# Retention and expert-choice MoE on one core: a third pair buffer for the gelu results, and a later, moved index transpose

## The chip, the cores and the metric

The kernel runs on one core of a Trainium2 chip. The metric is the device time of one execution, in microseconds (us). A core has five engines with an instruction queue each: TensorE (PE; its weight loads are shown as PEld), VectorE (DVE), ScalarE (ACT), GpSimd (POOL) and SyncE (SP). Each works its queue in order; across engines they wait on semaphores. SBUF is the on-chip memory, PSUM holds the matmul results in banks.

## The reference, cut to what matters

```
h = concat([patch_embed(x), txt], axis=1)          # B=32 samples, S=196+128=324 tokens, D=256
h = h + retention(layernorm(h))                    # 8 heads of 32, decay mask, groupnorm, gate, W2

def _L0_ffn_ref(x, gate_w, w1, w2):                # x = layernorm(h)
    k = int(2.0 * t / 8)                           # 81 tokens for each expert of a sample
    probs = softmax(einsum('ntd,ed->nte', x, gate_w))
    g, m = top_k(probs.transpose(0, 2, 1), k)      # each expert chooses its tokens
    xin = x[batch_idx, m]
    h = gelu(einsum('nekd,edf->nekf', xin, w1))    # 8 experts, hidden 1024
    h = einsum('nekf,efd->nekd', h, w2)
    return zeros.at[batch_idx, m].add(g[..., None] * h)
h = h + _L0_ffn_ref(layernorm(h))
```

## The kernel before

**Two streams, one written order.** The 32 samples ("images") are taken in nine groups of 2, 4, 4, 4, 4, 4, 4, 4 and 2. While the attention of one group's images runs, the eight experts of the group before it are worked on all samples of that group at once (n = 81 columns for each sample, 324 in a group of four). `attention_steps()` writes the attention stream, `expert_steps()` the expert stream, and `plan()` merges them by hand-set gaps and costs into one list of steps. Every engine walks this same list and issues its part of each step, so the list sets the order on all five queues.

**An image.** Its steps are ("attn", i, 0) to ("attn", i, 12): 0 embeds image i (PE, 24 matmuls), "norm1" and 1 normalise and turn it (DVE `xh`, PE L669, `turn(xh, pa, 0)` into banks 0 and 1 of `pa`), 2 to 4 project it, 5 and 6 make scores, 7 is the retention (ACT then copies it to `rT`), 8 the value rows and their norm (`rn`, in the buffer `sq`), 9 turns them back (`turn(rn, pa, 2)`, PE L669 again, banks 2 and 3) after which DVE makes `oT` (L1279), 10 is the output product (`mix`, PE L785, banks 2 and 3), "post" and "norm2" add, 11 writes `xhl` (POOL L1534) to DRAM, 12 the routing product, from which DVE makes `near` (L1292).

**The choice.** DVE finds the 81 best tokens of each expert and sample in 11 rounds ("choose": three instructions each), and "topk" writes them to `pack` (L1377). The step "index" has three parts: PE turns `pack` into PSUM (L868, `turn_index`), DVE copies that to `idx` (L1390), and POOL issues eight indirect DMAs (L1559, `fetch`) that gather the rows of the group's first two experts to `xg`; PE's `gather` (L882) turns those into `xin`. A group g is steady, `calm(g)`, for g = 1 to 6: there "index" of group g stands in the image of the next group with s = 1 (its second), between steps 8 and 9, and the experts of group g start at ("attn", i, 12) of that image.

**An expert.** `first` (PE L902, "mm1") makes eight slices f of the hidden layer, each six matmuls, in alternate banks of `pf`. ACT puts the gelu of each into `h1f` (L1041), which holds two pairs of slices:

```
act.wait_ge(m_1, m + 1)
if m >= 4:
    act.wait_ge(c_hl, m // 2 - 1)
act.activation(h1f[:, m // 2 % 2, m % 2, 0:n], pf[:, m % 2, 0:n], ACT.Gelu, ...)
```

Each pair is split into a high and a low fp16 part, `hidden`: the high part by ACT (L1049), or DVE (L1414) for one pair in four; the low part always by DVE (L1418, `split`, it counts `c_hl`). So a gelu waits until DVE has split the pair two before its own, and PE's slice f waits for the gelu of slice f - 2 (`c_gelu`). `second` (PE L924, "mm2") is the second product; `back` (PE L935) turns its result, ACT weighs it into `y` (L1069), and POOL adds it to the output by indirect DMAs (L1574), which wait for `c_y` and for the ones before them to land (`d_scat`).

Of the kernel before, what the change touches and what calls it, by code (L numbers as in the profile page):

```python
# [26 lines left out]
ACT = mybir.ActivationFunctionType  # L27
# [3 lines left out]
P = 128  # L31
# [6 lines left out]
S = NPATCH + NTXT  # L38
D = 256
DH = D // P  # L40
# [4 lines left out]
NE, FF = 8, 1024  # L45
FO = FF // P
CAP = 2 * S // NE
PAD = CAP + 1
SIZES = (2, 4, 4, 4, 4, 4, 4, 4, 2)
NG = len(SIZES)  # L50
# [4 lines left out]
SL = G * CAP  # L55
# [21 lines left out]
NR = 5  # L77
PASSES = ((0, 0), (1, 0), (0, 1))
DVE_PAIRS = (3,)
ACT_PAIRS = FO // 2 - len(DVE_PAIRS)  # L80


# [51 lines left out]
def calm(g):  # L134

    return 0 < g and g + 1 < NG and SIZES[g + 1] > 2
# [16 lines left out]
def attention_steps():  # L153

    left, front = {}, []

    def put(gap, step, i=None, where=None):
        front.append((gap, step))  # L160
        if where is not None:
            choose(i, where)

    def choose(i, where):
        g, n = rounds_behind(i, where, left)
        for _ in range(n):
            left[g] = left.get(g, ROUNDS) - 1
            front.append((0, ("choose", g, ROUNDS - 1 - left[g])))
            if not left[g]:
                front.append((0, ("topk", g)))  # L170

    put(0, ("attn", 0, 0))
    put(0, ("norm1", 0))
    for p in (1, 2, 3, 4):
        put(GAP[p], ("attn", 0, p))
    for i in range(B):
        g, s = GROUP[i]
        more = i + 1 < B
        for p in (5, 6, 7):
            put(GAP[p], ("attn", i, p))  # L180
        if g and s == 0:
            put(0, ("turnp", g - 1))
            put(0, ("choose", g - 1, -1))
        choose(i, "mask")
        put(GAP[8], ("attn", i, 8), i, 8)
        if more:
            put(0, ("attn", i + 1, 0))
        if s == 1 and calm(g - 1):
            put(0, ("index", g - 1))
        put(GAP[9], ("attn", i, 9))  # L190
        if more:
            put(0, ("norm1", i + 1))
        put(GAP[10], ("attn", i, 10), i, 10)
        if more:
            put(GAP[1], ("attn", i + 1, 1), i, 1)
            put(GAP[2], ("attn", i + 1, 2), i, 2)
        put(0, ("post", i), i, "post")
        if more:
            put(GAP[3], ("attn", i + 1, 3))
        put(0, ("norm2", i), i, "norm2")  # L200
        if more:
            put(GAP[4], ("attn", i + 1, 4), i, 4)
        elif g:
            choose(i, 4)
        put(GAP[11], ("attn", i, 11))
        if g and s == 0 and not calm(g - 1):
            put(0, ("index", g - 1))
        put(GAP[12], ("attn", i, 12))
        if i + 1 == FIRST[g + 1]:
            put(0, ("soft", g))  # L210
    g = NG - 1
    put(GAP_ROUTE, ("turnp", g))
    put(0, ("choose", g, -1))
    for r in range(ROUNDS):
        put(GAP_ROUND, ("choose", g, r))
    put(0, ("topk", g))
    put(0, ("index", g))
    put(GAP_REST, ("rest",))
    return front
# [124 lines left out]
def build(nc, x, txt, We, be, pos, Wq, Wk, Wv, W1, W2, gnw, gnb, gate, w1, w2, const, out):  # L344
    ctx = ExitStack()
    with ctx:
        def sb(name, shape, dt=F32):
            return ctx.enter_context(nc.sbuf_tensor(name, shape, dt))
# [49 lines left out]
        qT = sb("qT", [P, DH, S])  # L398
        kT = sb("kT", [P, DH, S])
        kt = sb("kt", [P, 2, D])  # L400
        rT = sb("rT", [P, DH, S])
        s2 = sb("s2", [P, DH, S])
        s2b = s2
        sbd = sb("sbd", [P, DH, 2, P])
# [42 lines left out]
        xin = sb("xin", [P, 2, DH, 2, SL], F16)  # L447
        wr = sb("wr", [P, 2, 2, 2, WH], F16)
        yT = sb("yT", [P, DH, SL])
        h1f = sb("h1f", [P, 2, 2, SL])  # L450
        h1 = sb("h1", [P, 2, 2, FO, SL], F16)
        raw3 = sb("raw3", [P, 3, WH])

# [33 lines left out]
        pf = ctx.enter_context(nc.psum_tensor("pf", [P, 4, 512], F32))  # L487

        turned = pf[:, 0:2, 0:G * PAD].bitcast(F16).rearrange("p b (k s n) -> p b k s n", k=2, s=G)

        def taken(e, hf):

# [53 lines left out]
        with nc.Block(no_gpsimd_drain=True) as block:  # L546
# [106 lines left out]
            def _(pe):  # L653
# [158 lines left out]
                def attention(i, p):  # L812
                    if p == 0:
                        if i == 0:
                            fold_weights()
                        embed(i)
                    elif p == 1:
                        pe.wait_ge(c_xh, i + 1)
                        turn(xh, pa, 0).then_inc(M_XT, 1)
                        if i == 0:  # L820
                            turn_output_weights()
                    elif p == 2:
                        project_q(i)
                    elif p == 3:
                        gated(i)
                        if i == 0:
                            fold_gate()
                    elif p == 4:
                        state(i)
                        if i == 0:  # L830
                            route_near(0)
                    elif p == 5:
                        pe.wait_ge(c_state, 2 * i + 1)
                        pe.wait_ge(c_near, i + 1)
                        scores(0, 0)
                        scores(1, 1).then_inc(M_SA, 1)
                    elif p == 6:
                        pe.wait_ge(c_scA, i + 1)
                        scores(2, 0).then_inc(M_SB, 1)
                    elif p == 7:  # L840
                        retain(i)
                    elif p == 8:
                        rows(i)
                    elif p == 9:
                        pe.wait_ge(c_rn, 2 * i + 2)
                        turn(rn, pa, 2).then_inc(M_RT, 1)
                    elif p == 10:
                        mix(i)
                    elif p == 12 and i + 1 < B:
                        route_near(i + 1)  # L850
# [9 lines left out]
                def turn_index(g):  # L860

                    pe.wait_ge(c_pick, g + 1)
                    if calm(g):
                        pe.wait_ge(c_rn, 2 * FIRST[g + 1] + 4)
                    else:
                        pe.wait_ge(c_far, min(FIRST[g + 1] + 1, B))
                    n = NE * SIZES[g]
                    pe.transpose(pa[0:CAP, 3, C_IDX:C_IDX + n], pack[0:n, :, 0], ident[0:n, 0:n]).then_inc(m_iT, 1)  # L868

                def gather(e, hf):  # L870

# [88 lines left out]
            def _(act):  # L960
# [75 lines left out]
                def first(e, f):  # L1036
                    m, n = FO * e + f, SIZES[group_of(e)] * CAP
                    act.wait_ge(m_1, m + 1)
                    if m >= 4:
                        act.wait_ge(c_hl, m // 2 - 1)  # L1040
                    act.activation(h1f[:, m // 2 % 2, m % 2, 0:n], pf[:, m % 2, 0:n], ACT.Gelu, scale=wsc[:, e % NE, 0:1])\  # L1041
                        .then_inc(c_gelu, 1)
                    if f == FO - 1:
                        load_weights(e + 2, 0)
                    if f % 2 and f // 2 not in DVE_PAIRS:
                        act.wait_ge(c_gelu, m + 1)
                        if f == 1 and e >= 2:
                            act.wait_ge(m_2, DH * (e - 1))
                        act.activation(hidden(e)[:, 0, f - 1:f + 1, :], h1f[:, m // 2 % 2, :, 0:n], ACT.Copy,  # L1049
                                       scale=wsc[:, e % NE, 1:2]).then_inc(c_hh, 1)  # L1050

                def second(e):
# [47 lines left out]
            def _(dve):  # L1100
# [279 lines left out]
                def index(g):  # L1380
                    n = NE * SIZES[g]
                    dve.wait_ge(m_iT, g + 1)
                    if calm(g):
                        dve.wait_ge(M_RT, FIRST[g + 1] + 2)
                    elif g + 1 < NG:
                        dve.wait_ge(M_NEAR, FIRST[g + 1] + 2)
                    if g >= 2:
                        for k in range(2):
                            dve.wait_ge(d_gath[k], fetched(NE * (g - 2) + NE - 2 + k))
                    dve.tensor_copy(idx[:, g % 2, 0:n], pa[0:CAP, 3, C_IDX:C_IDX + n]).then_inc(c_idx, 1)  # L1390

                def place(g):

# [13 lines left out]
                def split(e, f):  # L1407

                    q, k, n = (FO * e + f) // 2, f // 2, SIZES[group_of(e)] * CAP
                    hi, pair = hidden(e)[:, 0, f - 1:f + 1, :], h1f[:, q % 2, :, 0:n]  # L1410
                    scale = wsc[:, e % NE, 1:2]
                    if k in DVE_PAIRS:
                        dve.wait_ge(c_gelu, 2 * q + 2)
                        dve.tensor_scalar(hi, pair, scale, None, ALU.mult).then_inc(c_hd, 1)  # L1414
                        dve.wait_ge(c_hd, len(DVE_PAIRS) * e + DVE_PAIRS.index(k) + 1)
                    else:
                        dve.wait_ge(c_hh, ACT_PAIRS * e + k - sum(j < k for j in DVE_PAIRS) + 1)
                    dve.scalar_tensor_tensor(hidden(e)[:, 1, f - 1:f + 1, :], pair, scale, hi, ALU.mult, ALU.subtract)\  # L1418
                        .then_inc(c_hl, 1)
# [229 lines left out]
```

## Time and profile before

| | before |
|---|---|
| median of 3 runs | 1924.41 us (1916.70, 1924.41, 1926.34) |
| the profiled execution's own time | 1916.5 us |
| its span, first to last instruction | 1913.4 us |
| TensorE's mean granted clock | 0.957 of full |
| PE matmuls busy | 1657.8 us, 87% of the span |
| PE weight loads busy | 1284.4 us, 67% |
| DVE busy | 1333.6 us, 70% |
| ACT busy | 786.9 us, 41% |
| POOL busy | 766.2 us, 40% |

The profile is of one execution. The engine that is busy 87% of the time leaves some 255 us in which it does no matmul; the question for any change is which of those pieces it ends, and what ends them next.

### The profile page before, as it was taken

To read this page: it belongs to the slowest core of one execution; us is meant where nothing else is said; L and a number is where in the kernel's file an instruction comes from. 1 tells how busy PE (TensorE), PEld (TensorE's weight loads), DVE (VectorE), ACT (ScalarE), POOL (GpSimd) and SP (SyncE) were. 2 spreads that over 40 slices of the span, in tenths; PEclk is the share of its full clock that TensorE was granted. 3 is DMA by queue.
4 is the path that set the end of the run, shared out by engine and by line. 5 is a ranking of instruction groups with operands and counts; after the bars stand their busy time and mean duration, and the time that the engine had idled before them with its cause. 6 is when DMAs were issued, how large, how long until landed. Compare 5 with 4: busy or idle time off the path is not lost. (4 is left out here: it accounts for less than half of the span.)

```text
span 1913.4 us, 38597 instructions
## 1 busy us (share of the span) xinstructions
PE 1657.8 (87%) x15178; PEld 1284.4 (67%) x15178; DVE 1333.6 (70%) x3507; ACT 786.9 (41%) x1486; POOL 766.2 (40%) x598
## 2 busy tenths in 40 slices
PE   3876777668998899899998999989988999799887
PEld 2544666557776677677776777667767777566676
DVE  3778787896688777966687668866796567654332
ACT  0221343433443344434443444344444445255464
POOL 0100322125442464335432554246533553365364
PEclk9988888889999999999999999999999999899999
DMA  9975588648876798768874887589876875356575
GB/s 130 199 151 96 84 194 201 138 139 170 172 172 150 147 195 171 165 112 181 178 173 100 182 182 174 141 158 188 183 150 129 175 160 158 97 166 176 146 235 148
DMA packets 215469, 304.64 MB, mean 159 GB/s; under 512 B 60642, under 2 KB 189882, under 8 KB 196858
## 3 DMA queue, kind: packets, MB, share of 16 engines
q1 hardware_dynamic: 139186, 123.86, 37.7%
q10 hardware_dynamic: 20552, 135.65, 21.2%
q0 software_dynamic: 55552, 42.68, 14.1%
q8 instruction: 120, 1.97, 0.4%
q14 instruction: 59, 0.48, 0.1%
HBM read 242.52 MB, written 59.41 MB: 158 GB/s over the span
## 5 line engine op out<-in xcount | busy, mean ns | idle before, releaser
L902 PE MATMUL pf<-xin,wr 128*128 128x324 f16 (+1 forms) x3456 | 486.3, 289 | 66.4 <-ACT h1f L1041 61.2
L1574 POOL DMA_INDIRECT out_dram<-y,slout x200 | 354.9, 1775 | 414.9 <-ACT y L1069 266.8
L924 PE MATMUL pf<-h,wr 128*128 128x324 f16 (+1 forms) x3456 | 464.5, 292 | 0.0
L902 PEld LDWEIGHTS pf<-xin,wr 128*128 128x128 f16 x3456 | 311.7, 98 | 197.9 <-issue 58.4
L924 PEld LDWEIGHTS pf<-h,wr 128*128 128x128 f16 x3456 | 320.4, 100 | 112.7 <-issue 0.3
L1559 POOL DMA_INDIRECT xg<-x_split,idx x256 | 276.7, 1081 | 259.1 <-DVE idx L1390 170.9
L1041 ACT ACTIVATE h1f<-pf,wsc 128x324 f32<-128x324 f32 (+1 forms) x576 | 277.1, 497 | 236.0 <-PE pf L902 174.7
L1418 DVE SCALAR_TENSOR_TENSOR h<-h1f,wsc,h 128x648 f16<-128x648 f32 (+1 forms) x288 | 250.3, 879 | 150.6 <-ACT h L1049 148.0
L1058 ACT COPY yT<-pf 128x324 f32<-128x324 f32 (+1 forms) x144 | 56.9, 398 | 367.5 <-PE pf L924 367.5
L661 PE MATMUL pa<-we,xt 128*98 128x256 f32 x768 | 176.2, 387 | 0.0
L1049 ACT ACTIVATE h<-h1f,wsc 128x648 f16<-128x648 f32 (+1 forms) x216 | 167.4, 775 | 7.0
L661 PEld LDWEIGHTS pa<-we,xt 128*98 128x98 f32 x768 | 166.3, 245 | 2.4
L1209 DVE TENSOR_TENSOR sc<-pa,cst 98x784 f32<-98x784 f32 (+1 forms) x96 | 98.4, 1053 | 49.4 <-PE pa L745 49.4
L1069 ACT ACTIVATE y<-pf,gs 128x256 f32<-128x256 f32 (+1 forms) x200 | 79.1, 462 | 97.8 <-PE pf L935 97.8
L1264 DVE TENSOR_REDUCE ss<-sq 128x16 f32<-128x512 f32 x64 | 32.3, 546 | 121.9 <-ACT sq L1027 121.3
L1529 POOL TENSOR_SCALAR s<-s,undo,gn 128x324 f32<-128x324 f32 x64 | 43.7, 764 | 179.8 <-DVE s L1236 172.3
L785 PE MATMUL pa<-w2g,oT 128*128 128x264 f32 (+2 forms) x512 | 97.8, 346 | 14.9 <-DVE oT L1279 14.9
L1543 POOL TENSOR_TENSOR kt<-xh,cst 98x512 f32<-98x512 f32 x32 | 44.5, 1392 | 138.1 <-DVE xh L1135 115.6
L745 PE MATMUL pa<-qT,kT 32*98 32x98 f32 (+1 forms) x1536 | 60.2, 292 | 42.5 <-DVE near L1292 41.6
L785 PEld LDWEIGHTS pa<-w2g,oT 128*128 128x128 f32 x512 | 78.8, 198 | 24.6 <-DVE oT L1279 17.4
L745 PEld LDWEIGHTS pa<-qT,kT 32*98 32x98 f32 (+1 forms) x1536 | 48.5, 191 | 59.3 <-issue 53.5
L1534 POOL TENSOR_TENSOR xhl<-xs,xhl 128x768 f16<-128x768 f32 x32 | 66.8, 2086 | 42.7 <-ACT xhl L1034 32.8
(165 smaller groups left out, 2159.0 us busy)
## 6 DMA issues: line engine op xcount, KB each, us to landing
wr<-w_split ACTq DMA_DIRECT2D x128, 1024.0 KB, 6.6
xt<-in_x_dram SPq DMA_DIRECT2D x160, 196.0 KB
xt<-in_x_dram SPq DMA_DIRECT2D x96, 189.0 KB
w_split<-wr SPq DMA_DIRECT2D x16, 1024.0 KB, 5.0
raw<-in_L_ffn_w_dram SPq DMA_DIRECT2D x24, 512.0 KB, 8.6
xe<-in_x_dram SPq DMA_DIRECT2D x32, 196.0 KB
out_dram<-h SPq DMA_DIRECT2D x32, 196.0 KB
x_split<-xhl SPq DMA_DIRECT2D x32, 196.0 KB
```

Of the source, the lines that this page charges most:

```text
L661: last = pe.matmul(pa[0:HP, 0, D * c:D * (c + 1)], patches(xt, j, c), we[:, j, :], start=j == 0, stop=j == ES - 1)
L745: last = pe.matmul(pa[0:n, r, o:o + n], kT[a, hf, t0:t0 + n], qT[a, hf, t0:t0 + n], start=True, stop=True)
L785: last = pe.matmul(pa[:, bank, o:o + d1 - d0], oT[:, hf, t0:t0 + P], w2g[:, hf, d0:d1], start=hf == 0, stop=hf == DH - 1)
L902: last = pe.matmul(pf[:, m % 2, 0:n], wr[:, e % 2, 0, wp, o:o + P], xin[:, e % 2, hf, xp, 0:n], start=k == 0, stop=k == 5)
L924: last = pe.matmul(pf[:, 2 + dh, 0:n], wr[:, e % 2, 1, wp, o:o + P], hidden(e)[:, hp, f, :], start=k == 0, stop=k == 3 * FO - 1)
L1041: act.activation(h1f[:, m // 2 % 2, m % 2, 0:n], pf[:, m % 2, 0:n], ACT.Gelu, scale=wsc[:, e % NE, 0:1])\
L1049: act.activation(hidden(e)[:, 0, f - 1:f + 1, :], h1f[:, m // 2 % 2, :, 0:n], ACT.Copy, scale=wsc[:, e % NE, 1:2]).then_inc(c_hh, 1)
L1069: act.activation(y[0:n, e % 2, c, :], pf[0:n, bank, o:o + D], ACT.Copy, scale=gs[0:n, group_of(e) % 2, e % NE, c:c + 1]).then_inc(c_y, 1)
L1209: return dve.tensor_tensor(dst, src, m, ALU.mult)
L1418: dve.scalar_tensor_tensor(hidden(e)[:, 1, f - 1:f + 1, :], pair, scale, hi, ALU.mult, ALU.subtract)\
L1559: pool.indirect_dma_start(out=xg[0:CAP, e % 2, s, :], out_offset=None, in_=scr_x[g % 3][0:SIZES[g] * S], in_offset=bass.IndirectOffsetOnAx ...
L1574: pool.indirect_dma_start(out=out_rows, out_offset=bass.IndirectOffsetOnAxis(ap=slout[0:n, g % 2, e % NE, c:c + 1], axis=0), in_=y[0:n, e ...
```

## The change

`h1f` gets three pair buffers (`NH = 3`) instead of two, so a gelu waits for the split of the pair three before its own. The room comes from `rT`, which now is the same memory as `kT`. In the steady groups the step "index" stands behind step 10 instead of ahead of step 9, and PE writes the turned index to bank 1 of `pa` instead of bank 3. PE then waits for `c_rT` (the copy out of banks 0 and 1) instead of `c_rn`; DVE's copy to `idx` no longer waits for `M_RT` (PE's turn of `rn` into banks 2 and 3); and PE's next turn of `xh` into banks 0 and 1 waits for `c_idx`.

```diff
+NH = 3
@@ attention_steps
-        if s == 1 and calm(g - 1):
-            put(0, ("index", g - 1))
         put(GAP[9], ("attn", i, 9))
         if more:
             put(0, ("norm1", i + 1))
         put(GAP[10], ("attn", i, 10), i, 10)
+        if s == 1 and calm(g - 1):
+            put(0, ("index", g - 1))
@@ build
-        rT = sb("rT", [P, DH, S])
+        rT = kT
-        h1f = sb("h1f", [P, 2, 2, SL])
+        h1f = sb("h1f", [P, NH, 2, SL])
+        def bank_of(g):
+            return 1 if calm(g) else 3
@@ tensor, attention, p == 1
+                        if i and GROUP[i - 1][1] == 1 and calm(GROUP[i - 1][0] - 1):
+                            pe.wait_ge(c_idx, GROUP[i - 1][0])
                         turn(xh, pa, 0).then_inc(M_XT, 1)
@@ tensor, turn_index
-                        pe.wait_ge(c_rn, 2 * FIRST[g + 1] + 4)
+                        pe.wait_ge(c_rT, FIRST[g + 1] + 2)
-                    pe.transpose(pa[0:CAP, 3, C_IDX:C_IDX + n], pack[0:n, :, 0], ident[0:n, 0:n]).then_inc(m_iT, 1)
+                    pe.transpose(pa[0:CAP, bank_of(g), C_IDX:C_IDX + n], pack[0:n, :, 0], ident[0:n, 0:n]).then_inc(m_iT, 1)
@@ scalar, first
-                    if m >= 4:
-                        act.wait_ge(c_hl, m // 2 - 1)
-                    act.activation(h1f[:, m // 2 % 2, m % 2, 0:n], pf[:, m % 2, 0:n], ACT.Gelu, scale=wsc[:, e % NE, 0:1])\
+                    if m >= 2 * NH:
+                        act.wait_ge(c_hl, m // 2 - NH + 1)
+                    act.activation(h1f[:, m // 2 % NH, m % 2, 0:n], pf[:, m % 2, 0:n], ACT.Gelu, scale=wsc[:, e % NE, 0:1])\
@@ vector, index
-                    if calm(g):
-                        dve.wait_ge(M_RT, FIRST[g + 1] + 2)
-                    elif g + 1 < NG:
+                    if not calm(g) and g + 1 < NG:
                         dve.wait_ge(M_NEAR, FIRST[g + 1] + 2)
-                    dve.tensor_copy(idx[:, g % 2, 0:n], pa[0:CAP, 3, C_IDX:C_IDX + n]).then_inc(c_idx, 1)
+                    dve.tensor_copy(idx[:, g % 2, 0:n], pa[0:CAP, bank_of(g), C_IDX:C_IDX + n]).then_inc(c_idx, 1)
```

PE's queue in image 19 (s = 1), where the index of group 4 is turned, before; `pack` is turned behind the embedding, ahead of `back`, four expert slices and the turn of `rn` (`sq`):

```order
L661 MATMUL pa<-we,xt 98x256 x12
L868 MATMUL pa<-cst,pack 81x32
L935 MATMUL pf<-cst,yT 128x128 x4
L935 MATMUL pf<-cst,yT 68x128 x2
L902 MATMUL pf<-xin,wr 128x324 x24
L669 MATMUL pa<-cst,sq 128x98 x2
L669 MATMUL pa<-cst,sq 128x128
L669 MATMUL pa<-cst,sq 128x98 x2
L669 MATMUL pa<-cst,sq 128x128
L902 MATMUL pf<-xin,wr 128x324 x12
```

and in the changed kernel, from its turn of `rn` on (lines are shifted by 5 to 7; L790 is the output product, L931 the second expert product):

```order
L674 MATMUL pa<-cst,sq 128x128
L674 MATMUL pa<-cst,sq 128x98 x2
L674 MATMUL pa<-cst,sq 128x128
L909 MATMUL pf<-xin,wr 128x324 x12
L790 MATMUL pa<-w2g,oT 128x264 x2
L790 MATMUL pa<-w2g,oT 128x128 x2
L790 MATMUL pa<-w2g,oT 128x136 x2
L790 MATMUL pa<-w2g,oT 128x264 x2
L875 MATMUL pa<-cst,pack 81x32
L931 MATMUL pf<-h,wr 128x324 x12
L674 MATMUL pa<-cst,xh 128x98 x2
L674 MATMUL pa<-cst,xh 128x128
```

The transpose of `pack` has moved behind 24 + 12 expert matmuls, the turn of `rn` and the output product, and stands 12 matmuls ahead of the turn of `xh`. In the first steady group the turn of `xh` follows it at once.

POOL's queue at the same place, before, with the semaphores that each row waits for:

```order
L1534 TENSOR_TENSOR xhl<-xs,xhl 128x3x256 [waits c_hi]
L1559 DMA xg<-x_split,idx 81x512 [waits d_xh1,mm_gather,d_xh0,c_idx]
L1559 DMA xg<-x_split,idx 81x512 x3
L1559 DMA xg<-x_split,idx 81x512 [waits mm_gather]
L1559 DMA xg<-x_split,idx 81x512 x3
L1574 DMA out_dram<-y,slout 10368x256 [waits d_scatter,c_y]
L1574 DMA out_dram<-y,slout 10368x256 x2
L1543 TENSOR_TENSOR kt<-xh,cst 98x512 [waits mm_state,c_xh]
L1529 TENSOR_SCALAR s<-s,undo,gn 128x324 [waits c_s2]
```

and in the changed kernel:

```order
L1539 TENSOR_TENSOR xhl<-xs,xhl 128x3x256 [waits c_hi]
L1579 DMA out_dram<-y,slout 10368x256 [waits d_scatter,c_y]
L1579 DMA out_dram<-y,slout 10368x256 x2
L1548 TENSOR_TENSOR kt<-xh,cst 98x512 [waits mm_state,c_xh]
L1564 DMA xg<-x_split,idx 81x512 [waits d_xh1,mm_gather,d_xh0,c_idx]
L1564 DMA xg<-x_split,idx 81x512 x3
L1564 DMA xg<-x_split,idx 81x512 [waits mm_gather]
L1564 DMA xg<-x_split,idx 81x512 x3
L1534 TENSOR_SCALAR s<-s,undo,gn 128x324 [waits c_s2]
```

The three additions to the output (L1579, L1574 before) and the product `kt` now stand ahead of the eight fetches of `xg`, not behind them.

## Rows read from the trace of the kernel before

**Rows 1.** What PE's matmuls waited for, 455 to 1490 us: total, times, longest.

```profile
PE pf L902 <- ACT h1f L1041: 29.1, 25, 1.8
...
PE pa L868 <- DVE pack L1377: 11.0, 5, 2.2
```

**Rows 2.** Timeline of PE, 1026 to 1074 us: start, us, [idle before <- what ended it].

```profile
1032.22 5.40 PE L661 MATMUL pa<-we,xt 128*98 128x256 f32 x24
1039.81 0.26 PE L868 MATMUL pa<-cst,pack 32*81 32x32 f32 x1 [2.19 <-DVE pack L1377]
...
1040.71 3.69 PE L902 MATMUL pf<-xin,wr 128*128 128x324 f16 x24
...
1046.82 1.82 PE L902 MATMUL pf<-xin,wr 128*128 128x324 f16 x12 [1.85 <-ACT h1f L1041]
1048.47 2.85 PE L785 MATMUL pa<-w2g,oT 128*128 128x264 f32 x16
...
1068.85 0.80 PE L882 MATMUL pf<-ident,xg 81*128 81x81 f16 x16 [1.08 <-ACT h1f L1041]
```

**Rows 3.** Timeline of DVE in the same stretch.

```profile
1041.50 0.32 DVE L1108 BATCH_NORM_AGGREGATE mv<-st 128x2 f32<-128x6 f32 x3
1045.06 0.18 DVE L1390 CAST idx<-pa 81x32 uint32<-81x32 f32 x1 [3.25 <-issue]
1045.17 1.68 DVE L1418 SCALAR_TENSOR_TENSOR h<-h1f,wsc,h 128x648 f16<-128x648 f32 x2
1046.77 1.01 DVE L1279 SCALAR_TENSOR_TENSOR oT<-pa,gn,s 128x324 f32<-128x324 f32 x2
...
1049.47 1.06 DVE L1135 TENSOR_SCALAR xh<-h,mv,rs 128x256 f32<-128x256 f32 x3
```

**Rows 4.** Timeline of ACT in the same stretch.

```profile
1046.14 0.53 ACT L1041 ACTIVATE h1f<-pf,wsc 128x324 f32<-128x324 f32 x1 [2.18 <-DVE h L1418]
```

**Rows 5.** Timeline of POOL, 1026 to 1075 us.

```profile
1045.56 1.43 POOL L1559 DMA_INDIRECT xg<-x_split,idx  x1 [29.28 <-DVE idx L1390]
...
1061.96 1.74 POOL L1543 TENSOR_TENSOR kt<-xh,cst 98x512 f32<-98x512 f32 x1
```

**Rows 6.** Timeline of DVE and POOL, 1012 to 1018 us.

```profile
1013.22 3.11 DVE L1292 TENSOR_TENSOR near<-near,std 128x24 f32<-128x24 f32 x1
1013.94 2.34 POOL L1534 TENSOR_TENSOR xhl<-xs,xhl 128x768 f16<-128x768 f32 x1
```

**Rows 7.** GpSimd's DMA queue from 1057 to 1062 us: packets, MB, share of 16 engines.

```profile
q0 software_dynamic: 395, 0.54, 53.8%
```

**Rows 8.** Timeline of PE, 974 to 1000 us.

```profile
988.38 1.82 PE L902 MATMUL pf<-xin,wr 128*128 128x324 f16 x12 [1.53 <-ACT h1f L1041]
...
990.37 2.93 PE L785 MATMUL pa<-w2g,oT 128*128 128x264 f32 x16
```

**Rows 9.** Timeline of DVE, 974 to 1000 us.

```profile
988.34 1.01 DVE L1279 SCALAR_TENSOR_TENSOR oT<-pa,gn,s 128x324 f32<-128x324 f32 x2
...
992.63 2.36 DVE L1418 SCALAR_TENSOR_TENSOR h<-h1f,wsc,h 128x648 f16<-128x648 f32 x2
```

**Rows 10.** Timeline of PE, 832 to 842 us.

```profile
833.74 5.14 PE L902 MATMUL pf<-xin,wr 128*128 128x324 f16 x24
```

**Rows 11.** Busy time of line 902 by window: PE, PEld, granted clock, DMA share, GB/s.

```profile
833.90:837.30 3.40, 3.40 (x14) 1.92 (x13) 0.50 0.40 6
```

**Rows 12.** Timeline of PE, 1635 to 1685 us.

```profile
1653.46 1.78 PE L902 MATMUL pf<-xin,wr 128*128 128x324 f16 x6 [7.35 <-ACT h1f L1041]
...
1661.85 0.34 PE L868 MATMUL pa<-cst,pack 32*81 32x32 f32 x1 [4.23 <-DVE pack L1377]
```

**Rows 13.** Timeline of DVE in the same stretch.

```profile
1656.82 0.69 DVE L1241 TENSOR_TENSOR sbd<-pa,cst 128x512 f32<-128x512 f32 x1 [1.56 <-PE pa L735]
```

**Rows 14.** Timeline of PE, 1606 to 1634 us.

```profile
1624.68 0.99 PE L902 MATMUL pf<-xin,wr 128*128 128x324 f16 x6 [1.24 <-ACT h1f L1041]
```

**Rows 15.** Timeline of PE, 418 to 456 us.

```profile
434.77 2.96 PE L785 MATMUL pa<-w2g,oT 128*128 128x264 f32 x16 [1.92 <-DVE oT L1279]
```

More of the change, by code:

```diff
@@ L1048, in first @@
                             act.wait_ge(m_2, DH * (e - 1))
-                        act.activation(hidden(e)[:, 0, f - 1:f + 1, :], h1f[:, m // 2 % 2, :, 0:n], ACT.Copy,
+                        act.activation(hidden(e)[:, 0, f - 1:f + 1, :], h1f[:, m // 2 % NH, :, 0:n], ACT.Copy,
                                        scale=wsc[:, e % NE, 1:2]).then_inc(c_hh, 1)
@@ L1409, in split @@
                     q, k, n = (FO * e + f) // 2, f // 2, SIZES[group_of(e)] * CAP
-                    hi, pair = hidden(e)[:, 0, f - 1:f + 1, :], h1f[:, q % 2, :, 0:n]
+                    hi, pair = hidden(e)[:, 0, f - 1:f + 1, :], h1f[:, q % NH, :, 0:n]
                     scale = wsc[:, e % NE, 1:2]
```

## The prediction

> **What bounds the kernel now.** I read the page first: PE matmuls are busy 87% of the span and no other engine above 70%, so time is won only where a gap of PE closes. The list of PE's waits, over the stretch in which the groups of four repeat, says which gaps there are [rows 1]: 29.1 us for gelus (`h1f`) and 11.0 us in five waits of 2.2 us for `pack`. The timelines of the engines then say what each waits for in turn. The reader is to follow one steady group, number 4, at 1032 to 1069 us.
>
> PE ends the embedding at 1032.22 + 5.40 = 1037.62, and stands 2.19 us until DVE has written `pack` [rows 2]. It then does `back`, 24 matmuls and the turn of `rn`. DVE is through with its statistics at 1041.82 and stands 3.25 us at the copy to `idx`, though the transpose for it ended at 1040.07: what it waits for is PE's turn of `rn` [rows 2, 3]. Behind the copy in DVE's queue are two splits, and a gelu waits 2.18 us for the first of them [rows 4]; PE, which needs that gelu, stands another 1.85 us [rows 2]. So two gaps of PE, 4.04 us, hang on where the index stands, and the second also on the two pair buffers.
>
> **The change, part by part.** *The index moved, in the five groups from 2 to 6.* PE goes on at 1037.62 instead of 1039.81, so all behind it comes 2.19 us earlier, the turn of `rn` too. DVE no longer stops at the copy. It splits the first pair at 1041.82 to 42.7 and the second, whose high part ACT now has 2.19 us earlier, to 43.5 (1.68 us for the two [rows 3]), and makes `oT` by 44.5 (1.01 us [rows 3]). PE's last 12 expert matmuls ahead of the output product took from 1046.82 to 1048.47, 1.65 us [rows 2]. Both gaps gone, they run from 1042.8, behind the turn, to 1044.4. So the output product starts at 1044.5 instead of 1048.47: 3.95 us saved, and DVE and PE arrive within 0.1 us of one another. That is the term's edge: anything more on DVE would show at once as a wait for `oT`.
>
> What is added there: the transpose of `pack` (0.26 us [rows 2]) is in PE's queue before and after. The copy takes 0.18 us of DVE [rows 3], now behind the norm of the next image. Norm and `xh` took from 1047.78 to 1050.53 [rows 3], so they end at about 1047.3; a high part and a split (about 1.4 us) bring DVE to 1048.7, where the turned index has been ready since 1047.6. The next turn of `xh` on PE waits for that copy. PE would be there at 1044.5 + 2.85 + 0.2 + 1.65 = 1049.2, the copy ends at 1048.9: no wait, with 0.3 us to spare.
>
> *POOL.* Its three additions to the output and `kt` move ahead of the fetches. `kt` was held until 1061.96 by them [rows 5]; now it runs at 1047.3, right behind `xh`. The row of another image shows what that does to DVE: with `kt` beside them two splits took 2.36 us [rows 9] instead of 1.68 [rows 3]. These 0.7 us are DVE's, just ahead of the copy to `idx`, and turn the 0.3 us to spare into a wait of about 0.4. I take 0.3 us for each group.
>
> The Trainium skill (GPSIMD Engine Reference, Specifications) says that GpSimd's SBUF interfaces are shared with VectorE, with contention for instructions with two SBUF inputs. A split has two, and the trace agrees with more than that row: `near`, 24 elements from two SBUF tiles, took 3.11 us while POOL's 2.34 us subtraction ran [rows 6]. The rule speaks against a change that brings POOL's work closer to DVE's busy stretch; by it each group could lose one such 3 us.
>
> The fetches start behind the copy, at about 1049.1 instead of 1045.56 [rows 5], and PE wants the first expert's rows at 1068.85 - 3.95 = 1064.9 [rows 2]. When do they arrive? Of the queue's packets 395, 0.54 MB, moved between 1057 and 1062 [rows 7], so the rows that were issued from 1045.56 on came 12 to 16 us later, behind the next image's load. If that load is what holds them, a later issue changes nothing and they are there by 1062. If all shift by the 3.5 us of the issue, they are there by 1065.5, and PE waits 0.6 us. I take 0.3. In all 3.95 - 0.3 - 0.3 = 3.35 us for a group, 16.8 us for five.
>
> *Group 1.* There PE has small experts, and behind the wait for `pack` it waits again for `oT`, 1.92 us [rows 15]: DVE is the bound, the turn of `xh` stands directly behind the transpose, and the copy (0.18 us and two hand-overs) is on the path. Bounds 0 and 2.5 us saved; I take 0.5.
>
> *The clock.* In group 3 the 24 matmuls behind the wait took 5.14 us [rows 10], in group 4 3.69 us [rows 2]: for 3.4 us the granted clock was 0.50, the level of 1.2 GHz [rows 11], after PE had stood 2.2 us. So such a piece costs 1.45 us. Without the standing it may go or move elsewhere: bounds 0 and, if a second of the six groups has one, 2.9; I take 1.5.
>
> *The third buffer by itself.* In each group's first image a gelu waits for a split without the index, and PE 1.53 us for the gelu, five times in the steady stretch [rows 8]. Without that wait the output product would start at 990.37 - 1.53 = 988.84, but `oT` is made until 989.35 [rows 8, 9], and DVE has no pause before it. So the wait turns into one of 0.6 us for `oT`, and 0.95 is saved, 4.8 us for five. Behind the steady stretch: 7.35 us for a gelu, followed by 4.23 for `pack` [rows 12]. DVE, nearly busy all along, sets when `pack` is there; PE can be early only by the time that DVE stood waiting for PE itself, 1.56 us [rows 13]. Bounds 0 and 7.35; I take 1.6. Three smaller ones in the tail, the largest of 1.24 us [rows 14], have nothing behind them that waits: bounds 0 and 3.7, I take 2.8. In the first 450 us DVE prepares weights and is the bound between all such waits: 0.
>
> **The sum.** 16.8 + 0.5 + 1.5 + 4.8 + 1.6 + 2.8 = 28.0 us. The profiled execution took 1916.5 us itself (span 1913.4 and 3.1 around it), so 1888.5 for one like it. The runs shown go from 1916.7 to 1926.34 with a median of 1924.41, 7.9 us above that profile. A median of three drawn from such a spread lies between; over the profile's time and the three runs the mean is 1921.0, and 1921.0 - 28.0 = 1893.0. I round up to 1894, since two terms sit on an edge of a few tenths.
>
> **The rivals.** (a) *DVE takes over.* The two engines meet at `oT` within 0.1 us. If DVE is 1 to 2 us later (splits stretched by POOL, a high part that ACT has late), only the 2.19 us or less is saved in each group: 16.8 falls to about 8, the sum to 18 to 20, the time to 1902. For it: rows 6 and 9; against it: at that point POOL only issues DMAs, and the rows of DVE beside those are not longer [rows 3, 5]. The rule of the GPSIMD Engine Reference in the Trainium skill, on GpSimd's shared interfaces, points to this rival. (b) *The rows come late.* A wait of PE for `xg` takes the place of the two removed. If a fetch takes 5 us longer than I allow, five groups lose up to 20 of the 28: 1921 - 8 = 1913, within 0.5% of before. For it: the arrival is as late as 16 us after the issue, and the end is only 3 us before PE wants it; against: POOL's additions are now out of the way, ahead of the image's load. (c) *Slower.* The same mechanism beyond its break-even: the sum is 28 us over six groups, so it decides when the rows for a group arrive more than 4.7 us later than I take, at 1069.6 on this clock; at 7 us later each group the time is 1921 + 14 = 1935. (d) *No effect of the buffer:* with the index moved, DVE splits in time and two buffers would do; the first images then still lose 1.53, and the tail its waits. This doesn't touch the index's term: 28.0 - 4.8 - 1.6 - 2.8 = 18.8, time 1902. Rows 8 and 12 speak against it, as no index stands there. (e) *More than forecast:* the clock stays up, `xh` and the fetch cost nothing, and what is earlier on PE closes other gaps: 28.0 + 1.4 for the clock, 3.0 for the two times 0.3 in five groups, 2.0 in group 1: 34.4, time 1887 from the mean.
>
> **How the numbers follow.** The forecast 0.52, (e) 0.10, (a) 0.12, (d) 0.08, (b) 0.11, (c) 0.07. A difference of 0.5%, some 9.6 us, is about what a measurement of this kernel can tell from none. The forecast and (a), (d) are beyond it, of (b) a part; so faster 0.83, same 0.10, slower 0.07. The range reaches up to 1911, a little short of (b)'s 1913, which leaves (c) and a part of (b) out, and down to what (e) gives from a run like the fastest, 1916.7 - 34.4 = 1882, less 5 for gaps that it may close besides: 1877.
>
> **What would show it.** Right: no wait for `pack` on PE in the six steady groups; the wait for `oT` below 0.7 us in the first images and near 0 in the second ones; waits for gelus over 455 to 1490 us down from 29.1 to about 12; `kt` right behind `xh`; the gather's own wait in the second images still ended by a gelu, 1.08 us, or by the fetch with some tenths more. Wrong: if the gather or the first slices of a new group wait for `xg` or `xin` by more than 2 us, if the turn of `xh` waits over 1 us for `idx`, or if DVE's splits grow to 3 us where `kt` or the subtraction now falls.

## The result, and the profile after

The changed kernel took 1912.07 us (median of 16 runs, 1901.36 to 1920.88) against 1918.82 us for the kernel before beside it (16 runs, 1913.46 to 1929.99): a ratio of 0.9957, 95% interval 0.9939 to 0.9975. Forecast were 1894 us and a range up to 1911. The gain is a quarter of the 28 us that the sum gave. The profiled execution took 1912.7 us, 1910.9 of them the span.

First the page's head and the gather's group, then PE's waits over the same stretch as in [rows 1], 455 to 1490 us: total, times, longest. Line numbers after the change are 5 to 7 higher (L902 is now L909, L868 is L875, L882 is L889).

```profile
PE 1660.3 (87%) x15178; PEld 1286.0 (67%) x15178; DVE 1348.4 (71%) x3507; ACT 786.9 (41%) x1486; POOL 767.8 (40%) x598
...
L889 PE MATMUL pf<-ident,xg 81*128 81x81 f16 x1024 | 60.8, 207 | 38.1 <-DMA xg<-x_split,idx 28.5
```

```profile
PE pf L889 <- DMA xg<-x_split,idx: 21.2, 7, 4.0
PE pf L909 <- ACT h1f L1048: 11.8, 15, 0.9
PE pa L750 <- DVE near L1299: 11.6, 5, 2.9
PE pa L790 <- DVE oT L1286: 4.6, 10, 0.6
...
PE pa L674 <- DVE idx L1395: 1.8, 5, 0.4
```

The 11.0 us for `pack` are gone and the waits for gelus fell from 29.1 to 11.8, as foretold. A wait that was not in the list before, 21.2 us for the fetched rows `xg`, stands in their place. The timeline of PE in group 4 shows both, beside [rows 2]:

```profile
1037.72 2.32 PE L666 MATMUL pa<-we,xt 128*98 128x256 f32 x10
...
1046.81 2.96 PE L790 MATMUL pa<-w2g,oT 128*128 128x264 f32 x16 [0.35 <-DVE oT L1286]
1049.69 0.26 PE L875 MATMUL pa<-cst,pack 32*81 32x32 f32 x1
...
1052.07 0.75 PE L674 MATMUL pa<-cst,xh 98*128 98x98 f32 x6 [0.37 <-DVE idx L1395]
...
1066.61 0.44 PE L805 MATMUL pa<-gate,xT 128*128 128x16 f16 x12
1071.01 1.27 PE L889 MATMUL pf<-ident,xg 81*128 81x81 f16 x16 [3.96 <-DMA xg<-x_split,idx]
1072.08 3.44 PE L931 MATMUL pf<-h,wr 128*128 128x324 f16 x12
```

The embedding ends at 1037.72 + 2.32 = 1040.04. The output product starts 6.8 us later, before it was 10.85. The gather could start at 1067.05 (1066.61 + 0.44, the end of the work before it) and starts at 1071.01. The twelve matmuls behind it take 3.44 us where 1.81 is usual: the granted clock has fallen during the standstill (windows of line 931: busy time of PE and PEld, then the clock):

```profile
1071.00:1074.40 3.40, 2.32 (x9) 1.43 (x10) 0.50 1.01 335
```

POOL and DVE, in the same image: `kt` right behind `xh`, then the fetches, 12.2 us behind the end of the embedding; before it was 7.9 [rows 5].

```profile
1045.95 1.78 POOL L1579 DMA_INDIRECT out_dram<-y,slout  x1 [0.30 <-issue]
1049.86 1.28 POOL L1548 TENSOR_TENSOR kt<-xh,cst 98x512 f32<-98x512 f32 x1 [2.13 <-DVE xh L1142]
1052.24 1.45 POOL L1564 DMA_INDIRECT xg<-x_split,idx  x1 [1.10 <-DVE idx L1395]
```

The DMA queues, from 1052 to 1058 us in the first fence and from 1064 to 1070 in the second (packets, MB, share of 16 engines; packets overlap, so a share can pass 100%). q1 is SP's queue, mostly the next image; q0 is GpSimd's, to which the fetches belong:

```profile
q1 hardware_dynamic: 958, 0.76, 116.8%
q0 software_dynamic: 34, 0.00, 0.6%
```

```profile
q0 software_dynamic: 253, 0.34, 36.2%
```

Between 1058 and 1064 it is still 855 packets against 62. Four fetches are issued by 1058 and the fifth is starting, and next to nothing of them moves until SP's queue thins out. The Trainium skill (DMA: Bandwidth & Descriptors, Queues, rings and completion order) has each DMA engine take the queues with work in turn, packet by packet; if its packets are the ones the profile counts, the fetches would by that, as an estimate, have had about as many as the image. 34 against 958 is far from it, and the measurement decides; how the engines choose between the two queues no run here shows.

### The profile page after: what moved, and what is told of

It is laid out like the page before. It is cut to its first block and busy times, and to the rows that moved or that the text cites. A ratio compares the mean times of both kernels' runs of the same rounds, so it can differ in the third digit from the quotient of the medians.

```text
span 1910.9 us, 38595 instructions
## 1 busy us (share of the span) xinstructions
PE 1660.3 (87%) x15178; PEld 1286.0 (67%) x15178; DVE 1348.4 (71%) x3507; ACT 786.9 (41%) x1486; POOL 767.8 (40%) x598
## 5 line engine op out<-in xcount | busy, mean ns | idle before, releaser
L1579 POOL DMA_INDIRECT out_dram<-y,slout x200 | 355.4, 1777 | 519.5 <-ACT y L1076 440.6
L909 PE MATMUL pf<-xin,wr 128*128 128x324 f16 (+1 forms) x3456 | 481.5, 287 | 39.7 <-ACT h1f L1048 34.0
L931 PE MATMUL pf<-h,wr 128*128 128x324 f16 (+1 forms) x3456 | 466.0, 292 | 0.0
L909 PEld LDWEIGHTS pf<-xin,wr 128*128 128x128 f16 x3456 | 310.2, 98 | 167.1 <-ACT h1f L1048 34.1
L931 PEld LDWEIGHTS pf<-h,wr 128*128 128x128 f16 x3456 | 319.8, 100 | 113.5 <-issue 0.9
L790 PE MATMUL pa<-w2g,oT 128*128 128x264 f32 (+2 forms) x512 | 100.1, 352 | 22.3 <-DVE oT L1286 22.3
L1548 POOL TENSOR_TENSOR kt<-xh,cst 98x512 f32<-98x512 f32 x32 | 40.3, 1260 | 166.4 <-DVE xh L1142 143.9
L790 PEld LDWEIGHTS pa<-w2g,oT 128*128 128x128 f32 x512 | 80.0, 201 | 34.5 <-DVE oT L1286 27.1
L889 PE MATMUL pf<-ident,xg 81*128 81x81 f16 x1024 | 60.8, 207 | 38.1 <-DMA xg<-x_split,idx 28.5
```

The source lines that it names most:

```text
L790: last = pe.matmul(pa[:, bank, o:o + d1 - d0], oT[:, hf, t0:t0 + P], w2g[:, hf, d0:d1], start=hf == 0, stop=hf == DH - 1)
L909: last = pe.matmul(pf[:, m % 2, 0:n], wr[:, e % 2, 0, wp, o:o + P], xin[:, e % 2, hf, xp, 0:n], start=k == 0, stop=k == 5)
L931: last = pe.matmul(pf[:, 2 + dh, 0:n], wr[:, e % 2, 1, wp, o:o + P], hidden(e)[:, hp, f, :], start=k == 0, stop=k == 3 * FO - 1)
L1579: pool.indirect_dma_start(out=out_rows, out_offset=bass.IndirectOffsetOnAxis(ap=slout[0:n, g % 2, e % NE, c:c + 1], axis=0), in_=y[0:n, e ...
```

## The experiments

Two tables hold what all of them came to. "Issue" is the first fetch of a group, "in" the moment when 60 of the 64 completion events of its first expert's four fetches are there, both in us behind the end of the embedding of the index's image, groups 2 to 6; the wait is PE's for `xg`, 455 to 1490 us.

| kernel | issue | in | wait for xg | ratio to before |
|---|---|---|---|---|
| before | 7.9 to 9.4 | 23.7 to 28.1 | 0 | 1 |
| changed | 12.2 | 28.9 to 29.9 | 21.2 | 0.9957 |
| e1 buffer only | 7.9 to 9.4 | 22.7 to 26.7 | 0 | 0.9933 |
| e2 index only | 12.2 | 28.9 to 29.5 | 25.0 | 1.0002 |
| e3 index behind oT | 8.0 | 20.8 to 23.9 | 0 | 0.980 |
| e4 place behind load | 12.2 | 22.2 to 23.7 | 0 | 0.9881 |
| e5 fetch late | 11.3 | 28.0 to 29.6 | 23.2 | 0.9916 |
| e7 e3 and e4 | 8.0 | 22.4 to 23.6 | 0 | 0.9806 |
| e8 small load | 12.2 | 19.2 to 19.3 | 0 | 0.9886 |
| e10 weights late | 12.2 | 31.4 to 32.2 | 26.1 | 1.0033 |

The second is worked out from the ends of the embeddings: the time from one to the next, mean of five, in us. "Index's image" begins with those at 625, 831, 1038, 1243 and 1451 us (before), "first image" ends with them.

| | before | changed | e1 | e3 | e4 | e5 | e6 | e9 |
|---|---|---|---|---|---|---|---|---|
| index's image | 54.2 | 55.0 | 54.1 | 49.5 | 52.6 | 54.9 | 49.6 | 53.8 |
| first image | 55.5 | 54.2 | 53.2 | 53.0 | 54.3 | 53.3 | 50.3 | 51.3 |

**The halves of the change.** e1 has the buffer alone, e2 the index alone.

```diff
-NH = 3
+NH = 2
```

(that is e2; e1 is the kernel before with this constant at 3 and `rT = kT`.)

> The kernel before with three pair buffers for the gelus and nothing else: the index stays ahead of the turned rows, in bank 3. If the two halves of the change are independent (main theory), the fetches start as in the kernel before, PE's waits for pack stay at about 2.2 us in each steady group and no wait for xg over 1 us appears. The 1.53 us for a gelu in each first image turns into about 0.6 us for oT, the second images lose part of their 1.85 us, and the tail gives a few us: 8 to 12 us less than before, a ratio of 0.994 to 0.996. That would be as much as the whole change brings. Rival (the buffer has no part in the gain): within 0.1% of before. Rival (any speed-up of PE makes it wait for xg): a wait for xg of 1 to 2 us in the second images.

> The changed kernel with two pair buffers instead of three: only the index is moved. Main theory (the fetched rows land about 6 us later, measured from the end of the embedding, because the index is now issued behind the output product): PE waits for xg in each steady group by 1 to 4 us, less than the 2.7 to 4.0 of the changed kernel if its gelus hold it up by some 1.5 us again, and the time is about that of before, ratio 0.998 to 1.003. Rival (the wait for xg comes from the third buffer, since PE is ahead by it): no wait for xg over 1 us, the five groups keep most of 3.35 us each, ratio 0.991 to 0.994.

e1: 1906.18 us, 0.9933 (0.9913 to 0.9953); e2: 1921.45 us, 1.0002 (0.9985 to 1.0020). Waits of PE in e1, then in e2:

```profile
PE pa L869 <- DVE pack L1378: 11.0, 5, 2.2
PE pa L786 <- DVE oT L1280: 8.8, 10, 1.2
```

```profile
PE pf L909 <- ACT h1f L1048: 25.0, 25, 1.5
PE pf L889 <- DMA xg<-x_split,idx: 25.0, 6, 8.6
```

The buffer by itself gives at least as much as the whole change (the two intervals overlap); the index by itself gives nothing that can be told from noise. The main expectations of e1 and e2 held, with two misses: e1 gained 13 us, a little over the 8 to 12 expected, and in group 1 e2 waited 8.6 us for `xg`, not 1 to 4. Without the third buffer the 25 waits for gelus stay, so rival (d) is out.

**The index earlier.** e3 keeps the change but puts the index one step ahead, behind `oT`.

```diff
         put(GAP[9], ("attn", i, 9))
+        if s == 1 and calm(g - 1):
+            put(0, ("index", g - 1))
         if more:
             put(0, ("norm1", i + 1))
         put(GAP[10], ("attn", i, 10), i, 10)
-        if s == 1 and calm(g - 1):
-            put(0, ("index", g - 1))
```

> The changed kernel with the index one step earlier: pack is turned directly behind rn, into bank 1, and DVE copies it directly behind oT, ahead of the next image's norm; the fetches are issued ahead of POOL's additions to the output again, kt behind them. Main theory (late rows come from the late issue): the first fetch starts 7 to 8.5 us behind the end of the embedding instead of 12.2, the rows land at +24 to +26 us instead of +30 to +31, PE's wait for xg falls below 1 us in the steady groups and the time falls by some 15 us more than that of the change: a ratio to before of 0.984 to 0.989. Rival (the load of the next image and the choice's own transfers on SP hold the rows, not the issue): the rows still land at +29 to +31 and the ratio stays at 0.995. Rival (kt, now behind 8 fetches, is late for the state): a new wait for kt of 1 to 3 us in each group, ratio about 0.990.

Measured: 1877.58 us, 0.980 (0.9772 to 0.9827), more than expected, and the rows are in at +20.8 to +23.9, earlier than expected. The rival that `kt` comes late did not show: no wait of PE for it. One thing in the expectation was wrong: POOL's additions stay ahead of the fetches in e3 too, and only `kt` changes places with them. Group 4 in e3, on PE, DVE and POOL; the embedding ends at 1025.58:

```profile
1030.27 0.26 PE L875 MATMUL pa<-cst,pack 32*81 32x32 f32 x1
1030.46 1.83 PE L909 MATMUL pf<-xin,wr 128*128 128x324 f16 x12
1032.36 2.96 PE L790 MATMUL pa<-w2g,oT 128*128 128x264 f32 x16
```

```profile
1032.21 0.17 DVE L1395 CAST idx<-pa 81x32 uint32<-81x32 f32 x1
```

```profile
1033.57 1.07 POOL L1564 DMA_INDIRECT xg<-x_split,idx  x1 [0.30 <-issue]
...
1043.17 1.00 POOL L1564 DMA_INDIRECT xg<-x_split,idx  x1 [0.31 <-issue]
1044.20 1.05 POOL L1548 TENSOR_TENSOR kt<-xh,cst 98x512 f32<-98x512 f32 x1
```

The output product starts 6.8 us behind the embedding, exactly as in the changed kernel, so the two gaps of PE are closed all the same; the copy stands where DVE has no wait. `kt` at +18.6 makes nobody wait. Four of the five index's images come to 48.9 or 49.0 and one to 51.7, where before had 52.9 to 55.7. So 4.7 us a group were to be had, and the changed kernel, with its later copy and issue, got none of them.

**Is it the time of the issue?** e5 is e3 with one exchange on POOL, so PE and DVE have e3's orders.

```diff
         put(GAP[10], ("attn", i, 10), i, 10)
+        if s == 1 and calm(g - 1):
+            put(0, ("fetch", g - 1))
 ...
-                    elif step[0] == "index":
+                    elif step[0] == "fetch" or step[0] == "index" and not calm(step[1]):
                         fetch(NE * step[1])
                         fetch(NE * step[1] + 1)
```

> The kernel of e3 with one thing changed on POOL alone: kt and the first eight fetches are exchanged, so that POOL waits for xh first and issues the fetches where the changed kernel does, some 12 us behind the embedding; pack's transpose on PE and the copy to idx on DVE stay as early as in e3. If the time of the issue is what makes the rows late, they land at +29 to +31 us again, PE waits for xg by 2 to 5 us in each steady group and the ratio goes back to 0.993 to 0.996. If the gain of e3 came from PE and DVE (the copy to idx out of the way of the turn of xh) and not from the fetch, the ratio stays at 0.980 to 0.983.

Measured: 1907.6 us, 0.9916 (0.9888 to 0.9944), and the wait is back:

```profile
PE pf L891 <- DMA xg<-x_split,idx: 23.2, 9, 5.1
```

3.3 us later on POOL alone, and the rows come 4.1 to 8 us later. That takes back over half of e3's gain, and the index's images are back at 54.9 us, against 55.0 in the changed kernel and 49.5 in e3. The ratio stays 0.4% below that of the changed kernel, a little better than expected; that rest lies mainly in the first images (53.3 against 54.2), and no run isolates it.

**Is it what the rows stand behind?** e4 leaves the issue at +12.2 and lets SP load the next image first (from +0 instead of +5.8), the choice's own transfers behind it. e8 leaves all orders and shrinks one image load; left out is most of that image's pixels.

```diff
                         load_image(i + 1)
+                        while held:
+                            place(held.pop())
 ...
                     elif step[0] == "topk":
-                        place(step[1])
+                        if calm(step[1]):
+                            held.append(step[1])
+                        else:
+                            place(step[1])
```

```diff
+                    few = i >= 2 and GROUP[i - 2][1] == 1 and calm(GROUP[i - 2][0] - 1)
+                    A = SIDE // 8 if few else SIDE
                     def rows(c, shift):
-                        return x[i, c].rearrange("(a i) w -> i a w", i=PATCH)[:, :, shift:WPIX]
+                        return x[i, c].rearrange("(a i) w -> i a w", i=PATCH)[:, 0:A, shift:WPIX]
```

> The changed kernel, but in steady groups SP issues the next image's load first and the choice's own transfers (pack to DRAM and back to slot) behind it. If the image load holds the fetched rows, its three first issues come some 5 us earlier, the rows land at +25 to +27 us behind the embedding instead of +30 to +31 though they are issued as late as before this edit, and the wait for xg falls by 3 us a group: ratio to before 0.986 to 0.990. If the late issue alone is the cause, the landing stays at +30 and the ratio at 0.995.

> The changed kernel, in which one image load in each steady group, the one that is issued while the index is made, moves one of 14 rows of patches in each of its ten transfers instead of all; the number of transfers, the choice's own transfers on SP and all orders stay. Left out is the greater part of those images' pixels, so the output is that of other pictures. If the load's bytes hold the fetched rows, they land 8 to 13 us behind the first issue, at +20 to +25 us behind the embedding, the wait for xg goes and the ratio to before is 0.983 to 0.989. If the choice's many small transfers ahead of it hold them, or POOL's issues themselves, the rows still land at +29 to +31 and the ratio stays near 0.995.

e4: 1897.35 us, 0.9881 (0.9859 to 0.9903); e8: 1897.38 us, 0.9886 (0.9871 to 0.9900). In e8 the first expert's rows are in 7.0 us behind the first issue; in the changed kernel it takes 16.7 to 17.7. From 12 to 18 us behind the embedding, the queues in e8:

```profile
q0 software_dynamic: 192, 0.25, 14.4%
q1 hardware_dynamic: 259, 0.11, 12.0%
```

The 7.0 us are less than the 8 to 13 expected, and e4's rows, in at +22.2 to +23.7, are earlier than its +25 to +27; both ratios fell in their ranges. So the bytes of the image's load hold the rows, not POOL and not the choice's many small transfers, which e8 leaves as they were. e7, both cures together, gives what e3 gives, as it should when both cure one thing.

> The kernels of e3 and e4 in one: the index behind oT, and the next image's load ahead of the choice's transfers. Both cure the same thing, the late rows, so together they should give no more than e3 alone: 0.980. If the load, now out at +0 to +5 us, stands ahead of the fetches that start at +8, the first rows land at +20 to +24 us and not at +12 as in e3; PE wants them at about +27, so no wait for xg is expected either way. Against it: in e4 PE waited for near 10 times instead of 5, 24.1 us instead of 13.7; if that comes from the earlier load or transfers and not from the late index, the ratio here is about 0.986.

Measured: 1883.71 us, 0.9806 (0.9779 to 0.9833). PE waits for `near` 13.9 us in five, as in e3, so e4's ten waits do not come from the earlier load. The "+12 as in e3" of the expectation holds only for the first of e3's completion events; as the table counts, e3's first expert is in at +20.8 to +23.9.

**A theory that fell.** In the changed kernel ACT sends for a megabyte of expert weights at +4.2 instead of +8.6 to +10.1, since its gelus are no longer held up. SP's second transfer for the image then goes out at +10.4 to +12.5 instead of +6.3 to +8.4. I took that for why group 4's rows come 5.2 us later (the last event 6.5) when they are asked for only 4.3 later. e10 sends for the weights later:

```diff
-                    if f == FO - 1:
+                    if f == FO - 1 and late:
+                        held.append(e + 2)
+                    elif f == FO - 1:
                         load_weights(e + 2, 0)
```

> The changed kernel with one transfer later: the load of expert weights (1 MB, on ACT's queue) that goes out 4.2 us behind the embedding in the index's image is issued behind the copy of xT, at about +13.5; before the change it went out at +8.6 to +10.1. Index, fetches and SP's orders stay. If the earlier weights are what pushes the image load back, SP's transfers for the image are issued from +5.8 to about +11 without the pause of 5 us, the load is through by about +19, the fetched rows, issued at +12.2 as before, land at +22 to +26 instead of +30, the wait for xg falls below 1 us and the ratio to before is 0.987 to 0.991. If only the time of the fetch's issue counts, they land at +29 or later and the ratio stays at 0.995.

Measured: 1926.08 us, 1.0033 (1.0015 to 1.0050), worse than the change. SP's transfers do go out earlier, from +5.8 to +11.8 and with a pause of 2 us instead of 5 to 7, but the rows are in only at +32. The wait for them, and the weights' queue q10 beside q0 from +24 to +30:

```profile
PE pf L889 <- DMA xg<-x_split,idx: 26.1, 4, 6.8
```

```profile
q10 hardware_dynamic: 199, 1.50, 76.3%
q0 software_dynamic: 204, 0.28, 16.1%
```

Now the weights, asked for at +12.8 in the midst of the fetches, go beside them. I read this as: what counts is not one transfer but all large ones that are under way with the fetches. That is argued, as e10 moved the image's load and the weights at once. Between e3 and the changed kernel SP's load goes out alike (second transfer +10.6 to +11.8 in e3); there it is the first fetches, at +8, that are ahead of it. How the 1 to 2 us beyond the issue's own shift come about stays open.

**One more gap.** In the list that [rows 1] is taken from, a second large wait of the kernel before stands between the two lines shown, and the prediction passed over it as a gap to count:

```profile
PE pa L745 <- DVE near L1292: 13.8, 5, 2.8
```

In e3 it is the largest wait left, 13.7 us in five. Its row and the subtraction beside it:

```profile
1002.87 3.10 DVE L1299 TENSOR_TENSOR near<-near,std 128x24 f32<-128x24 f32 x1
...
1003.57 2.34 POOL L1539 TENSOR_TENSOR xhl<-xs,xhl 128x768 f16<-128x768 f32 x1
```

e6 lets the subtraction wait for it; e9 makes the same edit alone in the kernel before.

```diff
                         pool.wait_ge(c_hi, i + 1)
+                        if GROUP[i][1] == 0 and i + 1 < B:
+                            pool.wait_ge(c_near, i + 2)
```

> The kernel of e3, in which POOL's subtraction for xhl in each first image waits until DVE has made near. In e3 near took 3.1 us instead of 0.18 in five images, in the same microsecond in which POOL started the subtraction of 2.33 us, and PE waited 13.7 us in 5 times for it. If the two operations slow one another down when they run together, near is back at 0.18 us, the five waits of 2.8 us are gone and the ratio to before falls to 0.973 to 0.975. If near is long for another reason (its own wait), nothing changes: 0.980. Rival: the subtraction then falls on the next operation of DVE, a mask of the scores, which PE waits for as well; the gain is half or none.

> The kernel before, with the one edit of e6: POOL's subtraction for xhl in first images waits for near. If the collision has nothing to do with the index or the buffers, near takes 0.18 us in all images, the list of PE's waits over the steady stretch loses about 12 us for near, and the time falls by 12 to 22 us, the more the more pieces at the lower clock go: ratio 0.989 to 0.994. Rival: PE, earlier by 2.8 us in a first image, waits longer for the next gelu or for pack, since DVE and ACT are no earlier: ratio 0.997.

e6: 1860.37 us, 0.9685 (0.9658 to 0.9712), better than both kernels and than the 0.973 to 0.975 expected. e9: 1900.06 us, 0.9901 (0.9881 to 0.9922). In e6 `near` takes 0.18 us throughout (its form's row over 455 to 1490 us: ns minimum, median, maximum), and the split behind it now takes 2.65 us instead of 0.89, so the rival came true in part: the price moves to a later instruction of DVE, but to one that PE does not wait for:

```profile
L1299 DVE TENSOR_TENSOR near<-near,std x20: 182/182/186, 498.6 to 1433.5; 128x24 f32<-128x24 f32 x20
```

```profile
992.91 2.65 DVE L1423 SCALAR_TENSOR_TENSOR h<-h1f,wsc,h 128x648 f16<-128x648 f32 x1
```

The first images went from 50.2 to 54.6 us in e3 to 50.3 or 50.4, all five: 2.7 for the wait, and 1.6 more where a piece at the lower clock went with it. Of the pieces at that clock, 3.4 us each in the trace's record, those that begin between 455 and 1490 us come to 23.9 us before, 34.1 in the changed kernel, 6.8 in e3 and none in e6. The collision also accounts for part of the 20 us that e4 and e8 lack beside e3: about 10.5 us more of waits. With the fetches at +12 everything behind them in POOL's queue is later, the subtraction meets `near` in the index's images too, and PE waits for it ten times:

```profile
PE pa L756 <- DVE near L1305: 24.1, 10, 2.9
```

## Why the prediction was wrong

*Right: the gaps of PE.* No wait for `pack` in the steady groups; waits for gelus 11.8 us (forecast about 12); `oT` 0.56 us in first images (0.6) and 0.35 in second ones (0.1); `idx` 0.37 us (0.3 to 0.4); `kt` right behind `xh`, and two splits 1.56 + 0.87 us beside it, 2.4 together, as taken from [rows 9]. The output product starts at +6.8 (forecast 6.9). e3 then shows that this term, where nothing eats it, is worth 4.7 us a group, clock included. The prediction's own sign of being wrong, a wait for `xg` of more than 2 us, appeared in all six steady groups.

*Wrong: "The fetches start behind the copy ... I take 0.3", the term for the fetched rows.* It is a mis-sized term that turned the sum: measured 2.7 to 4.0 us of wait for the first expert's rows in groups 2 to 6 and 7.1 in group 1, 24.6 in all, 3.7 more for the second expert's rows in groups 2 and 3, and about 2 us more behind three of them at the lower clock. Its upper bound was wrong too. I let the arrival shift by no more than the issue, 3.5 us, and took only 1062 to 1065.5 for possible. In group 4 the issue shifted by 4.3 us [rows 5] and the last arrival by 6.5, from 24.4 to 30.9 us behind the embedding, where PE wanted them at 27.0. The lower bound, "if that load is what holds them, a later issue changes nothing", was the error in thought: a load that holds the rows is a queue, and a later place in it costs what went in between. I had named the image's load as what stands ahead, but from [rows 7] I took only when the rows moved, not for how long that load fills the engines, nor that it would move itself; the windows of the queues before and after that row would have shown the first. Nor had I followed SP's and ACT's transfers to their new times. e5 shows the term alone: 3.3 us later on POOL alone, 23.2 us of waits.

*Rival (b)* is what happened. It had the mechanism and 1913 us (measured 1912); that the numbers are so close is partly luck, since group 1, the first images and the clock missed their terms as well. It had a chance of 0.11, because what it asked for, 5 us more than I allowed, lay beyond that bound.

*Index's images:* forecast 16.8 + 1.5 of gain; measured, from the second table, 5 × 0.8 = 4 us of loss, clock included.

*Group 1:* forecast 0.5 gained; its image, 47.6 us before, took 53.8, with the wait of 7.1. Of the 6.2 lost, 2.5 are in e1 as well, where the index wasn't moved. The waits for `pack` and `oT`, 2.8 + 1.9 us before, became one of 4.1 for `oT`, so what the term weighed came out at 0.6; but the prediction had no term for late rows in this group.

*The clock:* forecast 1.5 gained. Three more pieces at the lower clock begin in 455 to 1490 us than before; at the prediction's 1.45 us each that is an estimated 4.4 lost, which the numbers by image contain.

*First images:* forecast 0.95 each. e1 shows 55.5 to 54.55 in the one of group 2, just that, and 52.9, 50.0 and 52.9 in the next three, where pieces at the lower clock (and once the wait for `near`) went too; 55.9 in the last. That makes 11 us in five instead of 4.8. With the whole change 6.2 of these are left.

*The tail:* forecast 4.4. From the embedding that ends at 1506.43 us before and at 1508.46 after, to the end of the span, it is 407.0 and 402.4: 4.5 saved, but not where I had put it all. The wait of 7.35 + 4.23 us [rows 12] became one of 11.8 for `pack`, so that place gave nothing (forecast 1.6), as by my reading DVE sets when `pack` is there, and the smaller waits gave the rest.

*Rival (a)*, DVE taking over, did not decide here: DVE and PE meet at `oT` within 0.35 us. In e4 and e8, where the rows are on time, a collision of DVE and POOL, at `near`, is the largest wait that remains.

## To carry to other kernels

When a step that issues a transfer moves, ask first what stands in the DMA queues at its old and its new time: read the queues in windows from its issue to its landing, and count every transfer that now goes in between, those of other engines at their new times too. A time of arrival that looks fixed by a load is not safe against a later issue. So copy an index and issue its fetch as early as a free bank and the waiting engines allow; here one step earlier, behind `oT`, turned 0.9957 into 0.980.

## What the hardware showed

- A gather of 4 × 81 rows of 1 KB took 7.0 us from first issue to landing (60 of 64 events) with the DMA engines mostly free (e8), 10 to 19 behind or beside an image's load, and 19 to 20 with the weights' load in their midst (e10).
- A DVE instruction with two SBUF inputs that normally takes 0.18 us takes 3.1 us when a POOL subtraction of 2.34 us starts 0.7 us behind it, and both end within 0.1 us of one another. Moving the subtraction moves the price to the next such instruction, 0.89 to 2.65 us. The Trainium skill (SBUF — State Buffer, SBUF: two separate sides) has VectorE and GpSimd contend for one port pair, which whoever starts first holds for its whole instruction. The rows agree that one is blocked until the other ends, but by the profile's starts, which are rough on POOL, it was the earlier one that waited.
- Around a standstill of PE of 3.96 us (group 4) the trace records 6.8 us at a granted clock of 0.50, the level of 1.2 GHz, from 1070.2 us on: twelve matmuls took 3.44 us instead of 1.81, the next 32 1.66 instead of 0.95.
